# A read turns the state by a PE transpose in place of identity columns in its fp32 product

**Profile.** How to read it: one execution, slowest core, us unless ns; L and a number is a source line. 1 busy time by engine, 2 the same in 40 slices (tenths; PEclk the granted TensorE clock), 3 DMA queues, 4 the chain that set the end, 5 groups by cost and what they waited for, 6 DMA issues and landing times.

```text
span 624.1 us, 28185 instructions
## 1 busy us (share of the span) xinstructions
PE 587.2 (94%) x11015; PEld 464.1 (74%) x11015; DVE 531.1 (85%) x2335; ACT 453.6 (73%) x2244; POOL 191.2 (31%) x427
## 2 busy tenths in 40 slices
PE   7887888999999999999999999999999999999973
PEld 2554454788888788888888888888799888888762
DVE  5789997899888888888898899898767788999985
ACT  4687796677777777777777777777757677777664
POOL 1545365000000000010000000000100588888886
PEclk9999999999999999999999999999999999999998
DMA  6000000000000000000000000000030000000001
GB/s 215 2 2 1 2 1 2 4 3 4 4 3 4 4 3 4 4 4 4 3 4 4 4 3 3 4 4 4 9 64 3 3 20 19 16 16 19 15 20 30
DMA packets 8629, 8.30 MB, mean 13 GB/s; under 512 B 944, under 2 KB 7088, under 8 KB 8496
## 3 DMA queue, kind: packets, MB, share of 16 engines
q1 hardware_dynamic: 8208, 5.51, 3.2%
q10 hardware_dynamic: 288, 0.99, 0.6%
HBM read 3.35 MB, written 2.10 MB: 9 GB/s over the span
## 4 chain that ended last, share of the span: by engine, by line
PE 76%; DVE 9%; issue 5%; POOL 4%; ACT 4%; DMA 1%; POOLq 0%; SPq 0%; DVEq 0%
PE PS L1454 28%; PE PS L1501 16%; PE PS L1656 6%; PE PS L1472 4%; PE PS L1466 2%; PE PS L1461 2%; PE PS L1403 2%; PE PS L1404 2%; PE PS L1410 2%; PE PS L1634 2%; PE PS L1339 2%; PE PS L1378 2%; PE PS L1362 1%; PE PS L1645 1%; PE PS L1390 1%
## 5 line engine op out<-in xcount | busy, mean ns | idle before, releaser
L613 ACT ACTIVATE y<-PS 128x16 f16<-128x16 f32 x512 | 99.0, 193 | 128.0 <-PE PS L1466 124.3
L1501 PE MATMUL PS<-ballast,ident 128*128 128x245 f16 (+6 forms) x661 | 152.0, 300 | 0.0
L1013 DVE TENSOR_TENSOR y_lo<-ys,y 128x16 f16<-128x16 f32 x512 | 98.2, 192 | 52.9 <-ACT ys L614 40.8
L1454 PEld LDWEIGHTS PS<-y,res_hi 128*128 128x128 f16 x2048 | 97.7, 96 | 52.6 <-ACT y L613 19.0
L1454 PE MATMUL PS<-y_lo,res_hi 128*128 128x8 f16 x2048 | 128.2, 168 | 0.0
L1454 PE MATMUL PS<-y,res_hi 128*128 128x8 f16 x2048 | 127.7, 168 | 0.1
L1454 PE MATMUL PS<-y,res_lo 128*128 128x8 f16 x2048 | 123.4, 166 | 0.0
L444 POOL TENSOR_TENSOR small<-small,minus_half 128x2 f32<-128x2 f32 x32 | 22.6, 706 | 304.3 <-DVE y_lo L1013 272.1
L614 ACT ACTIVATE ys<-PS 128x16 f32<-128x16 f32 x512 | 103.8, 203 | 0.0
L575 ACT ACTIVATE prob<-PS,exp_up,sc 128x512 f32<-128x512 f32 x128 | 102.3, 806 | 1.5 <-PE PS L1390 1.3
L580 ACT ACTIVATE prob_hi<-PS,exp_up,sc 128x512 f16<-128x512 f32 x128 | 103.1, 812 | 0.0
(11 more groups left out here) (225 smaller groups left out, 1368.9 us busy)
## 6 DMA issues: line engine op xcount, KB each, us to landing
ys<-in_x SPq DMA_DIRECT2D x8, 256.0 KB, 8.0
out<-gate_all SPq DMA_DIRECT2D x24, 64.0 KB, 1.5
mats<-in_mats ACTq DMA_DIRECT2D x1, 709.0 KB, 5.1
h_last<-h_all SPq DMA_DIRECT2D x4, 128.0 KB, 3.2
gate_last<-gate_all SPq DMA_DIRECT2D x4, 128.0 KB, 2.7
out<-gate_last SPq DMA_DIRECT2D x16, 32.0 KB, 1.9
rows<-in_rows ACTq DMA_DIRECT2D x1, 257.5 KB, 8.0
wall<-in_wall SPq DMA_DIRECT2D x1, 256.0 KB, 4.8
```

The source lines that it names most:

```text
L613: a_.activation(y16[:, :].rearrange("p (m b) -> p m b", m=NH), pre, ACT.Tanh, scale=back).then_inc(y16_ready, 1)
L1013: v.tensor_tensor(y_lo[:, :], ys[:, :, bass.ds(i * STEPS + (1 + t), 1)].rearrange("p n o -> p (n o)"), y16[:, :], ALU.subtract).then_inc(l ...
L1454: t_.matmul(dst[:, m, :], wts[:, k, m * P:m * P + P], st[:, k * B:k * B + B], start=False, stop=False, skip_group_check=True)
L1501: t_.matmul(at[:, 0:size], ident16[:, :], ballast[:, 0:size], start=False, stop=True, skip_group_check=True)
```

**Starting point.**

| what | value |
|---|---|
| time, median of 3 runs | 626.57 us (626.38 to 626.89) |
| span of the profiled execution | 624.1 us |
| TensorE busy, whole span | 587.2 us, 94% |
| VectorE busy, whole span | 531.1 us, 85% |
| ScalarE busy, whole span | 453.6 us, 73% |
| GpSimd busy, whole span | 191.2 us, 31% |
| 478 to 583 us: TensorE, VectorE, ScalarE, GpSimd busy | 102.97, 92.81, 73.92, 82.07 of 105.00 us |
| 478 to 583 us: granted TensorE clock | 1.00 |
| 600 to 624 us: granted TensorE clock | 0.89 |

**Task.**

```python
def readout(s):
    return jax.nn.gelu(_ln(s, ro_g, ro_b) @ W_ro.T + b_ro, approximate=False)

def res_step(prev, xt):
    new = jnp.tanh(xt + prev @ W_res.T)
    new = LEAK * new + (1.0 - LEAK) * prev
    return (new, new)
...
reservoir_out = readout(res_states)
...
ssm_out = readout(ssm_states)
gate = jax.nn.sigmoid(x @ W_gate.T + b_gate)
return reservoir_out * gate + ssm_out * (1.0 - gate)
```

**Modification.** Before, one half of a state is multiplied with 258 fp32 columns: 129 that are the identity (and a zero), which turn the half, and 129 that are the weights and the column for the mean. Afterwards the product has the 129 columns of weights and mean alone, and a transpose on TensorE, with the same half as its stationary operand, turns it. The turned halves stand side by side at the start of the bank, and the product and the mean behind them; the addresses that ScalarE and VectorE read move accordingly. For the first half the transpose comes ahead of the product, for the second behind it. The copies of the identity into the operand, during setup, go away.

```diff
-        ro_pair = sb("ro_pair", [P, NH, 2 * (P + 1)])
+        ro_pair = sb("ro_pair", [P, NH, P + 1])
...
-            g.memset(ro_pair[:, :, P:P + 1], 0.0)
-            g.memset(ro_pair[:, :, 2 * P + 1:2 * P + 2], -1.0 / H)
+            g.memset(ro_pair[:, :, P:P + 1], -1.0 / H)
...
-                    a_.activation(r_mean[:, e, r:r + 1], PS[:, read_banks(j, e) + r, 3 * P + 2:3 * P + 3], ACT.Copy).then_inc(r_mean_ready, 1)
+                    a_.activation(r_mean[:, e, r:r + 1], PS[:, read_banks(j, e) + r, 3 * P:3 * P + 1], ACT.Copy).then_inc(r_mean_ready, 1)
...
-                    pairs = PS[:, read_banks(j, e) + r, 0:2 * (P + 1)].rearrange("p (m n) -> p m n", m=NH)
-                    a_.activation(r_sq, pairs[:, :, 0:P], ACT.Square, bias=r_mean[:, e, r:r + 1], accum_out=r_ss[:, e, r:r + 1]
+                    pairs = PS[:, read_banks(j, e) + r, 0:NH * P].rearrange("p (m n) -> p m n", m=NH)
+                    a_.activation(r_sq, pairs, ACT.Square, bias=r_mean[:, e, r:r + 1], accum_out=r_ss[:, e, r:r + 1]
...
                 for m in range(NH):
-                    v.tensor_copy(ro_pair[:, m, 0:P], ident[:, :])
-                    v.scalar_tensor_tensor(ro_pair[:, m, P + 1:2 * P + 1], PS[:, 0, 0:P], -1.0 / H, ro_s[:, m, :], ALU.mult, ALU.add)
+                    v.scalar_tensor_tensor(ro_pair[:, m, 0:P], PS[:, 0, 0:P], -1.0 / H, ro_s[:, m, :], ALU.mult, ALU.add)
...
-                return v.scalar_tensor_tensor(r_pre[:, e, r, :], PS[:, read_banks(j, e) + r, 2 * P + 2:3 * P + 2],
+                return v.scalar_tensor_tensor(r_pre[:, e, r, :], PS[:, read_banks(j, e) + r, 2 * P:3 * P],
...
             def read_one(r, m, j, e):
-                bank = PS[:, read_banks(j, e) + r, 0:3 * (P + 1)].rearrange("p (g n) -> p g n", n=P + 1)
-                dst = bank[:, 0:3:2, :] if m == 0 else bank[:, 1:3, :]
+                bank = PS[:, read_banks(j, e) + r, :]
...
-                t_.matmul(dst, src, ro_pair[:, m, :].rearrange("p (g n) -> p g n", n=P + 1),
-                          start=m == 0, stop=m == NH - 1, skip_group_check=True).then_inc(read_piece, 1)
+                if m == 0:
+                    t_.transpose(bank[:, 0:P], src, ident[:, :])
+                one = t_.matmul(bank[:, NH * P:NH * P + P + 1], src, ro_pair[:, m, :], start=m == 0, stop=m == NH - 1, skip_group_check=True)
+                if m == 1:
+                    one = t_.transpose(bank[:, P:2 * P], src, ident[:, :])
+                one.then_inc(read_piece, 1)
```

**Predicted.** TensorE was taken to lead the scan from 480 to 566 us, VectorE afterwards. 5.4 us from some 20 tiles and 0.4 from the last reads, less 0.8 for VectorE, gave 5.0 us: 621.6 us, between 618.5 and 625.0.

**Outcome.** The edit saved 0.58% of the run time.

The changed kernel takes 622.19 us (median of 20 executions), beside 626.38 us for the kernel before in the same runs: the medians are 4.2 us apart. The ratio of the mean times is 0.9942, with a 95% interval of 0.9927 to 0.9957, so about 3.6 us faster by the means, in which the long executions of the changed kernel weigh more. The prediction was 621.6 us, within 618.5 to 625.0. The profiled execution took 620.56 us, with a span of 618.7 us against 624.1. The kernel before stays within 624.6 and 627.3 us; the changed one runs from 619.7 up to 628.1 (one execution of 633.5 us counts as slow and is left out), and its span goes with its mean granted clock: 617.9 us at 0.995, 618.7 at 0.991, 621.5 at 0.980, 625.2 at 0.972, 626.3 at 0.968.

A forecast was written before the change was run, and what follows sets the result against it.

The forecast's parts named there:

- The price of a read: Each read on TensorE: product 0.25 us plus transpose 0.10, about 0.35 us against 0.44, so 0.09 us less.
- the rival by which the loads and the switch between transposes and products eat the gain: Reads on TensorE: third weight load and switching cost over 0.09 us; 0.05 us more on 100 reads, 631 us; slower 0.07.
- How much of it reaches the scan: Scan, 480 to 566 us: three of four steps gain, about 0.27 us a tile, some 20 tiles, 5.4 us.
- the last two bodies: Scan from 566 us: VectorE leads there, so no gain was counted.
- the step with a read alone: Scan step of 0.88 us: held by the loop from TensorE through ScalarE's tanh and back, so a shorter read gives nothing.
- a reserve of 0.8 us for VectorE: Taken off the sum of 5.8 us because VectorE, busy 92.8 of 105.0 us, soon sets the pace.
- the reading that three steps of four wait for TensorE alone: Scan tiles: three of four steps carry extra work or a VectorE wait ahead of the read, gaining about 0.27 us a tile.
- The reads after the scan: Last reads, after the scan ends: about 0.4 us gained.

**Why the prediction was right in its time, and where its sum was not.**

The kernel is faster because a read holds TensorE for 0.34 us in place of 0.44, and this shortens the seven bodies that contain reads from 124.14 to 120.42 us. That is the main cause of the measured gain of about 0.6%: with the setup of the kernel before put back and only the reads changed, these bodies took 120.17 us. That the time came within 0.6 us of the forecast was partly luck, because errors cancelled.

- *The price of a read.* It was put at 0.09 us less, from a transpose that held TensorE for 0.10 us and products at 0.25 us. Measured: 0.10 us less, the product 0.23 and the transpose 0.11. That the state is loaded as weights a third time cost nothing that could be seen, and the rival by which the loads and the switch between transposes and products eat the gain didn't come about. The page "TensorE: Matmul & The Clock Gate" of the Trainium skill, in "Part 4: PE-mode transpose", gives about 275 ns for a bf16 transpose in one kernel's context; the recorded duration of the fp32 transpose here is about the same (0.27 us). What it holds the engine for, from its start to the next start, is 0.11 us.
- *How much of it reaches the scan.* Three of a tile's four steps were to gain 0.09 us each, 0.27 us a tile; the fourth, with a read alone, was to gain nothing because the loop through ScalarE's tanh would hold it; and nothing was to come from the last two bodies. Over the last seven bodies with their 28 tiles it was 0.13 us a tile: 3.18 us in the first five, where 5.4 had been forecast, and 0.54 in the last two. This is the step of the sum that failed, in two ways. It chose the wrong steps: the step with a read alone went from 0.88 to 0.78 us where nothing disturbed it, so TensorE held it, while one of the two steps with a feed gained nothing (1.18 us on average before, 1.20 after). And it looked at the wrong engine: it had a reserve of 0.8 us for VectorE as the next limit, and left out GpSimd, although that was busy for 82 of 105 us. In the changed kernel GpSimd works through whole tiles without a rest, in 4.10 us where two of the bodies take 4.25 us a tile, and delays the scan through VectorE's queue. With GpSimd's four blend operations cut from 128 to 16 columns in both kernels, the change is worth 5.80 us in these bodies in place of 3.72, and the step with a read alone gains 0.09 us on average in place of 0.03. The same cut takes 5.00 us from the kernel before, so GpSimd cost time there too: the reading that three steps of four wait for TensorE alone was too simple.
- *The start.* Nothing was forecast for it, and 1.1 us came from it. The shorter setup shifts GpSimd against VectorE by some 40 ns, and a one-column operation of VectorE takes 0.16 us in place of 1.16, because it now starts 0.03 us ahead of a GpSimd operation of 512 columns and no longer 0.01 us behind it. With the old setup put back and the reads left changed, it took 1.16 us again. The page "SBUF — State Buffer" of the Trainium skill, in "SBUF: two separate sides", says that VectorE and GpSimd share a pair of ports, and that when VectorE's operation has two SBUF inputs, as this one does, and GpSimd's reads SBUF, the one that starts first keeps the pair for its whole instruction; the starts here agree with it. Another 0.6 us of the earlier start lie ahead of this point and differ from execution to execution. The 1.1 us are read from the traces; in the times they are lost in such differences.
- *The granted clock.* The prediction has no word on it. In the profiled execution of the kernel before it stays at 2.4 GHz (1.00) until TensorE has finished. In the changed kernel it falls to 1.2 GHz (0.50) from 594 to 601 us in the profiled execution, and at 514 us in a variant of it with a few matmuls of zeros from tile 18 on, where the body took 19.68 us in place of 17.0. Of the other executions the mean clock is known: it was below 0.988 in ten of the twenty of the changed kernel and in none of 22 of the kernel before. The span goes with it, from 617.9 us at a mean clock of 0.995 to 626.3 at 0.968, so that the median lies some 2 us above the three executions at 0.994 and more. With matmuls of zeros in the whole read stage, six executions lay within 619.7 and 621.4 us, although those matmuls cost 0.9 us; six with the old setup put back, without such matmuls, lay within 620.3 and 626.0. The reads that became shorter leave TensorE with less to do; that this, and not the form of the transposes, makes the clock fall is likely but was not separated.
- *The reads after the scan.* 0.4 us were forecast. In the two profiled executions where the clock held (with matmuls of zeros in the whole read stage, and with the old setup) the stretch from the last tanh to the end took 22.4 us in place of 23.1; in the profiled execution of the changed kernel the fall of the clock made it 23.6.

Taken together, the two profiled executions are 5.4 us apart: 3.7 from the bodies with the reads, 1.1 from the setup, 0.6 of the start and 0.4 in the 25 bodies ahead of the reads that lie within chance, and 0.4 lost behind the last tanh. The medians are only 4.2 us apart, because a falling clock takes about 2 us back.

**What to carry to other kernels.**

Where several engines share a loop, price the next engine before the gain is multiplied by the number of turns: add up the work that each of them has per turn (here 4.1 us a tile on GpSimd against a period of 4.3 to 4.4) and don't expect the gain to go below the largest of them. An engine that stays under the period can still cost time where another's queue waits for it: with less work on GpSimd the seven bodies of the kernel before became 5.0 us shorter as well. Don't settle by assumption which steps an engine holds; the step taken to gain nothing was one that gained.

When work is taken from TensorE, look at its mean granted clock in every execution. Here the fall showed in the spread of the times, and in the median only as a gain that was some 2 us smaller.

A setup that changes by a few instructions can move the start by a microsecond; compare the stages of two traces from one common instruction to another, and don't put the whole difference down to the change.

**What the runs showed of the hardware.**

An fp32 transpose of 128 columns is recorded as one instruction, holds TensorE for 0.11 us behind a product of the same half state, and loads its weights once in 0.14 us; a product of 129 fp32 columns is two instructions and holds it for 0.23 us. A VectorE operation on one column took 1.16 us in place of 0.16 when it started 0.01 us behind a GpSimd operation on 512 columns; the time is part of its duration, and the trace lists no wait for it. With the clock at half for about 10 us, a body of 16 steps of this scan took 19.68 us in place of 17.0, so the scan fell 2.7 us behind.
